# A three-layer graph attention kernel: transpose of z1 by VectorE blocks and DMA, the mix behind the first product two units ahead, source scores spread by DMA, the residual kept in X

### Which function is being tuned?

```
for l in range(3):
    si = x @ attn_w[l, :256];  sj = x @ attn_w[l, 256:]
    s = si[:, :, None] + sj[:, None, :] + attn_b[l]
    s = where(s >= 0, s, 0.2 * s);  s = where(mask, s, -inf)
    agg = softmax(s) @ x
    h = layernorm(x + agg) * g1[l] + beta1[l]
    ff = gelu(h @ W1[l] + b1[l]) @ W2[l] + b2[l]        # hidden width 1024
    x = layernorm(h + ff) * g2[l] + beta2[l]
out = layernorm(x_input + x)
```

### What was edited?

- z1 of unit t + 2 is no longer transposed on TensorE. VectorE transposes it in 32 x 32 blocks into res1 (`z_blocks`), SyncE stores that to a DRAM tensor and reads it back in four transfers that put the blocks in their places (`turn_z`), and ScalarE and VectorE make ht_hi and ht_lo from the SBUF tile zt_raw where they read PSUM before.
- The mix runs for unit t + 2 in place of t + 1, after all eight blocks of the first product; softmax and scores run for t + 3, the dots for t + 4.
- The source scores are transposed in blocks on VectorE (128 x 32) and spread by a store and a broadcast read (`spread_sj`). The first two units keep the old way for the scores, the first unit for z1.
- The residual h is written over the unit's place in X and not into q; q is gone.
- The input's last eight groups are loaded in four steps of the first layer instead of at the start.

The diff, cut to its core:

```diff
+            def turn_z(u):
+
+                sp.wait_ge(z1_blocks_done, u)
+                sp.dma_start(z_parts, res1[:, :]).then_inc(z1_stored, 16)
+                hold(sp, z1_stored, 16 * u)
+                hold(sp, ht_lo_done, u)
+                quarters = z_parts.rearrange("(a s) (c n) -> c s a n", a=C, c=C)
+                for c in range(C):
+                    sp.dma_start(zt_raw[c * Q:(c + 1) * Q, :, :, :].rearrange("p a n r -> p a (n r)"),
+                                 quarters[c]).then_inc(zt_in, 16)
+
+            def spread_sj(u):
+
+                sp.wait_ge(sj_blocks_done, u - 1)
+                sp.dma_start(sj_parts, sj_blocks[:, :]).then_inc(sj_stored, 16)
+                hold(sp, neg_scores_done, u)
+                hold(sp, sj_stored, 16 * (u - 1))
+                sp.dma_start(sj_rows[:, :].rearrange("p (a n) -> p a n", a=C),
+                             sj_parts.rearrange("(o a s) r -> o a s r", o=1, a=C)[:, :, 0:G, :]
+                             .rearrange("o a b r -> o a (b r)").broadcast_to([P, C, G * Q])).then_inc(sj_in, 16)
...
+                if head:
+                    turn_z(1)
+                if last_of is not None:
+                    load_w1_halves(last_of + 1)
+                if mix:
+                    turn_z(t + 2)
                 if dots:
-
-                    hold(sp, adj_landed, 16 * t + 48)
+                    spread_sj(t + 4)
+
+                    hold(sp, adj_landed, 16 * t + 64)
                 if last_of is not None:
-                    load_parts(last_of + 1)
...
             def scale_residual(u):
 
-                pool.wait_ge(z1_done, G * u + G)
-
-                hold(pool, res2_done, 2 * u)
-                pool.tensor_tensor(by_graph(q[:, :]), by_graph(z1[:, :]), rows4(g1_rows, u), ALU.mult
+                hold(pool, z1_done, G * u + G)
+                pool.tensor_tensor(by_graph(xg(u)), by_graph(z1[:, :]), rows4(g1_rows, u), ALU.mult
                                    ).then_inc(q_step, 1)
 
             def shift_residual(u):
 
                 pool.wait_ge(c1_done, 1)
                 hold(pool, q_step, 2 * u + 1)
-                pool.tensor_tensor(by_graph(q[:, :]), by_graph(q[:, :]), rows4(c1_rows, u), ALU.add
...
+                if ahead:
+                    scale_residual(t + 1)
                 if piece is not None:
                     split_piece(*piece)
-                if scores:
-                    offsets(t + 2)
-                if mix:
-                    scales1(t + 1)
+                if ahead:
+                    shift_residual(t + 1)
                 if close:
                     scales2(t - 1)
-                if mlp:
-                    shift_residual(t)
+                if mix:
+                    scales1(t + 2)
                 if out:
                     normalise3(t - 2)
                 if before_last:
@@ -554,6 +615,8 @@
                 if close and update and not before_last:
                     scale_x(pool, t - 1)
                     shift_x(pool, t - 1)
+                if dots:
+                    offsets(t + 4)
...
             def h_high(u):
 
-                act.wait_ge(zt_mm, u + 1)
+                hold(act, zt_in, 16 * C * u)
                 for k in range(KD):
-                    act.activation(ps_mix[:, k, :], ps_mix[:, k, :], ACT.Identity, bias=col(beta1_cols, u, k),
-                                   scale=col(g1_cols, u, k)).then_inc(ht_step, 1)
-
-                need(act, hid_mm, KF * u)
-                need(act, ht_lo_done, u)
-                act.wait_ge(ht_step, KD * u + KD)
-                act.activation(ht_hi[:, :, :], ps_mix[:, :, :], ACT.Copy).then_inc(ht_hi_done, 1)
...
-                    x_high(t + 2)
+                    softmax_numerators(t + 3)
+                if ahead:
+                    h_high(t + 1)
                 if mix:
-                    normalise1(t + 1)
+                    normalise1(t + 2)
                 if scores:
-                    softmax_numerators(t + 2)
-                if mix:
-                    h_high(t + 1)
-                if scores:
-                    pt_high(t + 2)
+                    pt_high(t + 3)
+                    x_high(t + 3)
                 if close and update:
                     normalise2(t - 1)
-                if mix:
+                if ahead:
...
+                if not (isinstance(u, int) and u < 2):
+                    dve.wait_ge(dots_done, 2 * G * u + 2 * G)
+                    need(dve, sj_stored, 16 * (u - 2))
+                    dve.transpose(sj_blocks[:, :], neg_sj[:, :]).then_inc(sj_blocks_done, 1)
...
+                    dve.tensor_tensor(neg_scores[:, :].rearrange("p (b a r) -> p b a r", b=G, a=C),
+                                      sj_rows[:, :].rearrange("p (a b r) -> p b a r", b=G, a=C),
+                                      offset[:, :].rearrange("p (b a r) -> p b a r", b=G, a=C), ALU.add
+                                      ).then_inc(neg_scores_done, 1)
...
+            def z_blocks(u):
+
+                dve.wait_ge(z1_done, G * u + G)
+                dve.transpose(res1[:, :].rearrange("p (c n r) -> p c n r", c=C, n=G * KD),
+                              z1[:, :].rearrange("p (n c s) -> p c n s", n=G * KD, c=C)).then_inc(z1_blocks_done, 1)
...
             def h_low(u):
                 dve.wait_ge(ht_hi_done, u + 1)
 
-                need(dve, hid_mm, KF * u)
-                dve.tensor_tensor(ht_lo[:, :, :], ps_mix[:, :, :], ht_hi[:, :, :].bitcast(F32), ALU.subtract
-                                  ).then_inc(ht_lo_done, 1)
+                dve.wait_ge(hid_mm, KF * u)
+                dve.tensor_tensor(by_quarter(ht_lo), zt_raw[:, :, :, :].rearrange("p a n r -> p n a r"),
+                                  by_quarter(ht_hi).bitcast(F32), ALU.subtract).then_inc(ht_lo_done, 1)
...
-                    dve.tensor_tensor(res2[:, i * T:(i + 1) * T], ps_mlp[:, i, :], q[:, i * T:(i + 1) * T], ALU.add
-                                      ).then_inc(res2_done, 1)
+                    dve.tensor_tensor(res2[:, i * T:(i + 1) * T], ps_mlp[:, i, :],
+                                      X[:, bass.ds(group(u) * GD + i * T, T)], ALU.add).then_inc(res2_done, 1)
...
                 if close:
                     add_mlp(t - 1)
                 low(0)
-                if close and mix:
+                if head:
+                    add_mix(1, 0)
+                    add_mix(1, 1)
+                low(1)
+                low(2)
+                if head:
+                    statistics1(1)
+                    aggregate1(1)
+                if close:
                     statistics2(t - 1)
-                low(1)
+                    aggregate2(t - 1)
+                low(3)
+                if head:
+                    x_low(2)
+                low(4)
+                if head:
+                    invert_sums(2)
+                    z_blocks(1)
+                    pt_low(2)
+                low(5)
+                if scores:
+                    masked_scores(t + 3)
+                    leaky_minimum(t + 3)
+                low(6)
+                low(7)
                 if mix:
-                    add_mix(t + 1, 0)
-                low(2)
-                if mix:
-                    add_mix(t + 1, 1)
-                low(3)
+                    add_mix(t + 2, 0)
+                    add_mix(t + 2, 1)
+                    statistics1(t + 2)
+                    aggregate1(t + 2)
                 if scores:
-                    compare(t + 2)
-                low(4)
-                if mix:
-                    statistics1(t + 1)
-                elif close:
-
-                    statistics2(t - 1)
-                if close:
-                    aggregate2(t - 1)
-                if mix:
-                    aggregate1(t + 1)
-                for c in range(5, KF):
-                    low(c)
-                if scores:
-                    masked_scores(t + 2)
-
+                    invert_sums(t + 3)
                 if out:
                     add_input(t - 2)
-                elif scores:
-                    x_low(t + 2)
+                    statistics3(t - 2)
+                    aggregate3(t - 2)
+                if ahead:
+                    h_low(t + 1)
+                if dots:
+                    compare(t + 4)
+                    token_dots(t + 4, 0, 0 if head else piece[2] if piece is not None and piece[:2] == (1, 1) else 4)
+                if mix:
+                    z_blocks(t + 2)
                 if scores:
-                    leaky_minimum(t + 2)
-                if out:
-                    statistics3(t - 2)
-                    if scores:
-                        x_low(t + 2)
-                    aggregate3(t - 2)
+                    pt_low(t + 3)
+                    x_low(t + 3)
                 if before_last:
                     scale_x(dve, t - 1)
                     shift_x(dve, t - 1)
-                if scores:
-                    invert_sums(t + 2)
```

(90 more changed lines are left out.)

144 lines of the change are left out of this document (106 added, 38 removed).

### What does the profiler show before the change?

One profiled execution on the slowest core, in us unless ns is written; L12 is line 12 of the kernel. 1 busy time (PEld: TensorE's weight loads), 2 busy tenths in 40 slices (PEclk: granted clock), 3 DMA queues, 4 the chain that ended last, 5 costly groups with the idle time before them and its releaser, 6 DMA issues.

```text
span 1294.6 us, 28014 instructions
## 1 busy us (share of the span) xinstructions
PE 1241.7 (96%) x8256; PEld 1135.8 (88%) x8256; DVE 1011.7 (78%) x2794; ACT 1068.2 (83%) x1917; POOL 841.1 (65%) x940
## 2 busy tenths in 40 slices
PE   1799999999999999999999999999999999999993
PEld 1799999999989998999899989998999999999983
DVE  5677877787777777877877777778898899889766
ACT  1788888888888888888888888888888888888871
POOL 3547666766566556666675656565677777777766
PEclk9799999999999999999999999999999999999997
DMA  8800100010000231100100000030111111111111
GB/s 230 278 26 25 49 25 25 27 31 9 8 8 16 74 139 40 35 24 26 41 32 9 8 16 8 9 132 24 41 42 41 65 57 41 41 65 57 50 49 65
DMA packets 69814, 64.25 MB, mean 50 GB/s; under 512 B 7169, under 2 KB 60161, under 8 KB 69761
## 3 DMA queue, kind: packets, MB, share of 16 engines
q1 hardware_dynamic: 63008, 59.52, 14.1%
q10 hardware_dynamic: 6752, 4.08, 1.1%
HBM read 46.81 MB, written 16.78 MB: 49 GB/s over the span
## 4 chain that ended last, share of the span: by engine, by line
PE 95%; ACTq 1%; POOL 1%; DVE 1%; ACT 1%; issue 0%; DMA 0%; POOLq 0%; DVEq 0%; SPq 0%
PE ps_hid L1029 28%; PE ps_mlp L1055 14%; PE ps_mlp L1050 14%; PE ps_mlp L1051 14%; PE ps_hid L1033 14%; PE ps_mix L970 5%; PE ps_mix L1011 3%; PE ps_scores L989 2%; PE ps_scores L980 2%; ACTq L644 1%; POOL w_raw L485 0%; POOL scratch L467 0%; DMA out_dram<-w_raw 0%; DVE stats L792 0%; DVE dot_junk L717 0%
## 5 line engine op out<-in xcount | busy, mean ns | idle before, releaser
L1050 PE MATMUL ps_mlp<-w_hi,act_hi 128*128 128x256 f32 x1536 | 384.2, 289 | 0.0
L1051 PE MATMUL ps_mlp<-w_lo,act_hi 128*128 128x256 f32 x1536 | 372.4, 281 | 0.0
L821 DVE TENSOR_TENSOR act_lo<-ps_hid,act_hi 128x512 fp32r<-128x512 f32 x384 | 258.2, 683 | 139.8 <-ACT act_hi L633 136.2
L630 ACT ACTIVATE ps_hid<-ps_hid,b_cols 128x512 f32<-128x512 f32 x384 | 254.2, 662 | 114.7 <-PE ps_hid L1033 88.2
L1051 PEld LDWEIGHTS ps_mlp<-w_lo,act_hi 128*128 128x128 f32 x1536 | 289.6, 189 | 0.1
L1050 PEld LDWEIGHTS ps_mlp<-w_hi,act_hi 128*128 128x128 f32 x1536 | 289.2, 188 | 0.1
L1029 PE MATMUL ps_hid<-ht_hi,w_hi 128*128 128x512 f32 x768 | 241.9, 396 | 1.9 <-ACT ht_hi L623 1.9
L1029 PE MATMUL ps_hid<-ht_hi,w_lo 128*128 128x512 f32 x768 | 242.0, 396 | 0.0
L1033 PE MATMUL ps_hid<-ht_lo,w_hi 128*128 128x512 f32 x768 | 240.4, 394 | 0.0
L633 ACT ACTIVATE act_hi<-ps_hid 128x512 fp32r<-128x512 f32 x384 | 230.2, 600 | 12.1
L285 POOL TENSOR_TENSOR X<-X,g_rows 128x1024 f32 (+1 forms) x46 | 110.6, 2404 | 193.9 <-ACT X L597 193.9
(11 more groups left out here) (71 smaller groups left out, 2000.8 us busy)
## 6 DMA issues: line engine op xcount, KB each, us to landing
adj_in<-in_adj_dram SPq DMA_DIRECT2D x47, 256.0 KB, 2.8
w_raw<-in_x_dram SPq DMA_DIRECT2D x15, 512.0 KB, 3.4
out_dram<-w_raw SPq DMA_DIRECT2D x15, 512.0 KB, 3.3
X<-in_x_dram SPq DMA_DIRECT2D x1, 6144.0 KB, 24.9
w_raw<-in_L_gnn_W_dram SPq DMA_DIRECT2D x4, 1024.0 KB, 11.8
w_parts<-piece_hi SPq DMA_DIRECT2D x16, 256.0 KB, 2.1
w_parts<-w_raw SPq DMA_DIRECT2D x16, 256.0 KB, 2.1
w_raw<-in_L_gnn_W_dram ACTq DMA_DIRECT2D x2, 1024.0 KB, 10.1
```

Of the source, the lines that this page charges most:

```text
L630: act.activation(ps_hid[c % 3][:, :], ps_hid[c % 3][:, :], ACT.Gelu, bias=col(b1_cols, u, c)).then_inc(gelu_done, 1)
L821: dve.tensor_tensor(act_lo[:, c, :], ps_hid[c % 3][:, :], act_hi[:, c, :].bitcast(F32), ALU.subtract).then_inc(act_lo_done, 1)
L1050: pe.matmul(dst, act_hi[:, c, tok], w2_hi[:, c, :], start=(c == 0), stop=False)
L1051: pe.matmul(dst, act_hi[:, c, tok], w2_lo[:, c, :], start=False, stop=False)
```

### How fast was the old version?

| | before |
|---|---|
| time, median of 2 runs | 1296.61 us (1296.58 to 1296.63) |
| the profiled execution's own time | 1296.4 us |
| its span | 1294.6 us |
| PE busy | 1241.7 us (96%) |
| ACT busy | 1068.2 us (83%) |
| DVE busy | 1011.7 us (78%) |
| POOL busy | 841.1 us (65%) |
| HBM traffic | 46.81 MB read, 16.78 MB written |

### What was expected?

The prediction took TensorE to bound the kernel. From 1296.6 us it took off 28 us for two layers and added 5 us for the last layer, giving 1274 us, range 1243 to 1304.

### What happened to the run time?

New time over old: 1.1925, so slower.

| | before | after |
|---|---|---|
| time, median of 2 runs | 1296.61 us | 1546.37 us (1544.46 to 1548.28) |
| ratio, 95% interval | | 1.1925 (1.1897 to 1.1954) |
| the profiled execution's own time, span | 1296.4, 1294.6 us | 1544.46, 1542.7 us |
| PE busy | 1241.7 us (96%) | 1286.5 us (83%) |
| DVE busy | 1011.7 us (78%) | 1254.6 us (81%) |

TensorE has 560 matmuls less, and the kernel is 19% slower. Stretches of the trace (columns as in the earlier trace rows) show what happened: TensorE was busy 257 of 257 us, now 226, at a mean granted clock of 0.91 in place of 1.00, while VectorE's busy time rose. The second stretch of the earlier trace rows lies in the last layer of the kernel before, but mostly in the middle layer of the slower changed kernel; so a third is added, seven units of its last layer.

What follows compares the result with a forecast made beforehand.

Steps and rivals of the forecast that it cites:

- twelve transposes a unit are worth 63 us: Eight transposes of z and four of source scores leave TensorE: 4.9% of 1294.6 us, 1.3 us a unit, ending near 1234.
- The block transpose of 1024 columns is priced at 1.2 us: New block transpose on VectorE, priced like the nearest operation of that size at 1.2 us.
- VectorE's work is the old work plus 1.4 us: VectorE in the last layer: 22.6 + 1.4 = 24.0 us of work a unit, in order, plus waits.
- GpSimd is neutral: The residual written in X adds nothing to GpSimd's work, so it was taken as neutral.
- The round trips have over half a unit of time: The new DMA round trips were said to have over half a unit of time; no cost was added.
- The mix behind the first product makes a serial path: About 6.8 us in series after the last low part; ScalarE waits about 1 us, units 24.8 us, 28 us gained in two layers.
- the power on GpSimd at 1.3 us: The GpSimd power counted at 1.3 in the series of about 6.8 us behind the last low part.
- The last layer: 26.0 us a unit: VectorE's 24.0 us of work plus waits makes about 26.0 us a unit in the last layer, 5 us lost.
- The strongest way to be slower: VectorE's late finish delays low parts freeing the three hidden buffers, 1 us more every unit: units 26.3 us, kernel 1325 us.

Runs made afterwards that it cites:

- the run where GpSimd waited: The changed kernel with GpSimd's X*g and X+beta held until VectorE has finished the token dots and neg_si of that step; 1442.86 us, ratio 1.1148.

### Why was the prediction wrong?

The forecast was 1274 us (1243 to 1304), with 0.15 for slower by over 2%; measured were 1546 us, 19% slower.

**The main cause.** The change puts the second half of VectorE's token dots at the very end of its step, where GpSimd multiplies and shifts X (2.5 + 2.3 us) as soon as ScalarE has normalised it. The last dot, which reads two SBUF tensors, and neg_si, a 128x4 operation behind it, did not run beside these: they took 2.61 us instead of 0.42 and 2.10 instead of 0.22. These 4.1 us, in most units, make the residual sum and the low parts late, the low parts free the three hidden buffers, and TensorE stood 3.8 us a unit in two layers, about 6 us in the last, and then ran at half clock for some 3 us, 6 in the last layer. With GpSimd's four operations cut to a thirty-second of their width the changed kernel took 1372.4 us, 174 us less, while the same cut gave the kernel before 3.6 us; and the kernel before with only its dots and neg_si moved to the end of VectorE's step went from 1294 to 1415 us.

**The second cause.** The source scores' trip through DRAM closes a ring. It starts with the last dot, queues behind z's four reads, and lands 9.9 us later; with the masked scores, the exponentials, h and the next dots behind it the ring is 25.8 us, the length of a unit in the kernel with GpSimd's operations cut. With these still cut, all the dots ahead of the block transpose and the scores' trip issued ahead of z's, the kernel took 1310.2 us, 62 us less than 1372.4, and the waits for the scores were gone but for one. In the changed kernel itself this ring hardly shows (VectorE waits for sj_rows 7.2 us in all), since the first cause stretches the unit past it.

Point by point:

- *TensorE bounds the kernel, and twelve transposes a unit are worth 63 us, 24.4 us a unit at best.* Near: 30.1 us a unit less wait and slow clock is 24.7. No run reached it; the best, with GpSimd's operations cut and the scores sent sooner, has 25.2 us. It is a bound that only holds while everything else is on time.
- *The block transpose of 1024 columns is priced at 1.2 us.* Right: 1.244 us, and 0.21 us for the scores' block transpose of 32 columns.
- *VectorE's work is the old work plus 1.4 us, 24.0 us a unit in the last layer, and GpSimd is neutral, as it gets no more to do.* This step failed, and all the main loss comes from it. VectorE was busy 28.4 us a unit in the last layer (198.83 us in seven units) and 25.3 us before it (227.60 us in the nine units from 333 to 609 us), where the old 19.8 plus 1.4 is 21.2. With GpSimd's operations cut and the scores sent sooner it was 24.0 and 21.2 us: the sum of the instructions alone was right, and the instructions did not run alone. Work was summed engine by engine, without asking which instructions would run beside which. GpSimd was busy only 65% of the time before, and its two X operations ran beside VectorE's residual sum and low parts, which read PSUM: timeline of the kernel before,

```profile
609.71 1.29 DVE L831 TENSOR_TENSOR res<-ps_mlp,q 128x512 f32<-128x512 f32 x2 [0.33 <-ACT X L597]
612.76 0.69 DVE L821 TENSOR_TENSOR act_lo<-ps_hid,act_hi 128x512 fp32r<-128x512 f32 x1 [1.77 <-ACT act_hi L633]
613.37 1.39 DVE L792 BATCH_NORM_STATS2 stats<-res 128x6 f32<-128x256 f32 x4
```

```profile
609.90 2.39 POOL L285 TENSOR_TENSOR X<-X,g_rows 128x1024 f32 x1 [5.26 <-ACT X L597]
612.48 2.39 POOL L290 TENSOR_TENSOR X<-X,beta_rows 128x1024 f32 x1 [0.19 <-POOL X L285]
```

  The trace of the kernel before had the warning in it. Its low part of x, also with two SBUF inputs, takes 1.22 us in most units and 2.08 us in most of the last layer, where it starts beside GpSimd's sum for the residual (VectorE, then GpSimd):

```profile
1040.26 2.08 DVE L765 TENSOR_TENSOR x_lo<-X,x_hi 128x1024 fp32r<-128x1024 f32 x1
```

```profile
1038.88 2.38 POOL L512 TENSOR_TENSOR q<-q,c_rows 128x1024 f32<-128x1024 f32 x1
```

- *The round trips have over half a unit of time.* This held for z1: ScalarE waited for its return, in zt_raw, 0.5 us in the whole changed kernel. It failed for the scores: 9.9 us were needed and about 9.3 there, in the kernel with short GpSimd operations. I had looked at z alone.
- *The mix behind the first product makes a serial path, in which ScalarE waits about 1 us, and the unit ends at 24.8 us.* Near in number: with GpSimd's operations cut and the scores sent sooner the units are 25.2 us, and ScalarE waits 1.5 us before z1. But TensorE was busy 299.4 of 302.5 us in twelve of these units (from 133.92 to 436.46 us), so that it was this path that set their length is not shown. One term of the path, the power on GpSimd at 1.3 us, was a mean of the old trace in which some were lengthened beside VectorE's low part of x (1.98 us, against 1.04).
- *The last layer: 26.0 us a unit.* Near for the same kernel, 26.5; the changed kernel has 32 to 33.6.
- *The strongest way to be slower: VectorE's late finish frees the hidden buffers late, by 1 us a unit, 1325 us.* The right place and the right path, but no cause was given for the lateness, and the size was off: 4.1 us of hold-up became 3.8 us of wait and some 1.6 us of slow clock in a unit of two layers, and 6.2 and 2.8 us in one of the last (eight groups of two matmuls in 6.57 us, at 0.467 us each 3.74 at full clock). The sum is slightly off too: 1 us more in each of 47 units makes 1274 us into 1321.

What is left between 1310 and 1295 us lies in the first three units (96.7 us from table load to table load against 81.5 in the kernel before), at the two layer borders (82.2 against 77.1 for three units) and in the last layer. It was not pursued. The mix behind the first product was not tried by itself, and no kernel was found that has all of GpSimd's work and is free of both causes.

### What carries over to other kernels?

Before an instruction with two SBUF inputs is moved on VectorE, look at what GpSimd runs at that moment: sums of busy time say nothing of it, and an engine at 65% can cost more than one at 96%. Tell it in the trace by instructions of a known form whose length jumps (0.42 to 2.61 us) and whose end falls on another engine's end, and expect that a wait only moves the collision to the next such pair. Look for single long ones in the old trace too (here 2.08 against 1.22 us): the mean of a group hides them. For a trip through DRAM that was started by the last instruction of a step, add the whole ring, with the queue it stands in, before calling it hidden.

### What did the runs show of the hardware?

- In these traces a VectorE instruction with two SBUF inputs that starts after a wide GpSimd instruction (128x512 or 128x1024, read from SBUF) ends behind it, by somewhat less than its own length, however short it is: the dot of 0.42 us took 2.61 and ended 0.29 us behind, and the masked scores, 0.69 us alone, took 1.50 us in the mean where GpSimd was delayed onto them. Beside GpSimd's operations on 128x4 numbers no lengthening shows: the low part of h, two SBUF inputs, took 1.22 us at 692.73 us, from 0.37 us after the start of one of 1.04 us. Instructions with a PSUM input or with one SBUF input took no longer: the residual sum 1.27 to 1.29 us beside X*g, and the statistics (one SBUF input) 1.39 us. GpSimd is held too: in the kernel before, its power on 128x4 numbers took 1.98 us where it started 0.15 us after VectorE's low part of x, and 1.04 us where it started just ahead of it. By the Trainium skill, "SBUF — State Buffer", section "Who interferes with whom", a VectorE instruction with two SBUF inputs contends with a GpSimd instruction that reads SBUF, and one with at most one SBUF input outside the two-port modes does not. The trace agrees, in wide GpSimd instructions.
- neg_si has one SBUF tensor of 128x4 numbers and a scalar pointer, and was held all the same, 2.10 us against 0.22. The Trainium skill lists tensor_scalar, in the same section, among the operations that can enter a two-port mode and then contend; that this one had entered it was not shown by itself.
- The block transposes of 1024 columns, with one SBUF input, took 1.24 to 1.25 us in every run that has them, with GpSimd busy or not, and the one of 32 columns took 0.21 us at 702.80 us beside GpSimd's X+beta.
- TensorE ran its 3.8 us gap out, then granted clock was 0.75 in the first microsecond and 0.50 in the two after, which is 1.2 GHz; it was back at 1.00, 2.4 GHz, some 4 us after the restart. In the last layer it stood at 0.50 from the restart on, after a gap of 6.2 us, and was back some 6 us later. In the run where GpSimd waited, a gap of 1.15 us was followed by a granted clock of 1.00 throughout. The mean clock went with the waits: 0.903 changed, 0.963 with GpSimd waiting, 0.979 with GpSimd's operations cut and the scores sent sooner.
- Storing 16 KB of scores took 2.8 us from its issue to that of the read which waits for it, and the broadcast read landed 5.6 us (median) after its issue, in the run with short operations. The Trainium skill, "DMA: Bandwidth & Descriptors", section "Anatomy of one DMA — SWDGE (gpsimd) path", puts the fixed cost of a transfer at about 2 us, on another issue path than here; the store, which landed 2.7 us (median) after its issue in this run and 1.9 us in the changed kernel, is of that order.
